# Attention layer of a graph network: the one-hot on ScalarE, queries and keys stored head by head, probabilities also in PSUM

## What was changed

The one-hot of a batch moves from VectorE, one comparison, to ScalarE: the targets are negated, `Abs` gives the distance of every node number from the target (8 activations with the target as bias), and `Relu(1 - distance)` gives the one-hot. ScalarE's order is shifted by a step for it. The queries and keys are stored by (h, d), so that the score reduction reads its 16 channels side by side; the values stay by (d, h). The exponential is computed twice, once into PSUM (in the bank of the maxima), where the product with the values reads it, and once into the tile for the sum as before.

```diff
--- before.py
+++ after.py
@@ -265,6 +265,7 @@
         bias_in = sb_in(nc, ctx, "bias_in", [P, 1])
         bias_in_wide = sb_in(nc, ctx, "bias_in_wide", [P, P])
         bias_qkv = sb_in(nc, ctx, "bias_qkv", [P, 3 * D])
+        bias_all = sb_in(nc, ctx, "bias_all", [P, 3 * D])
         x_in = sb_in(nc, ctx, "x_in", [P, 3, CHUNK])
         qkv = sb_in(nc, ctx, "qkv", [P, 3, 3, 3 * D])
         w_loaded, scaled, wide_ready = sem("w_loaded"), sem("scaled"), sem("wide_ready")
@@ -309,7 +310,7 @@
             pe.wait_ge(w_inT_ready, 1)
             nc.tensor.matmul(mem.bank[1][:, 0:3 * D], w_inT[:, :], w_qkv[:, :], start=True, stop=True)
             nc.tensor.matmul(mem.bank[2][:, 0:3 * D], bias_in_wide[:, :], w_qkv[:, :], start=True, stop=True).then_inc(w_all_ps, 1)
-            pe.wait_ge(w_all_ready, 2)
+            pe.wait_ge(w_all_ready, 6)
 
             def products(s, i, m, on):
                 pe.wait_ge(x_loaded[m], 16 * (i + 1))
@@ -331,15 +332,20 @@
             nc.vector.tensor_copy(w_inT[:, :], mem.bank[0][:, 0:D]).then_inc(w_inT_ready, 1)
             dve.wait_ge(scaled, 2)
             dve.wait_ge(w_all_ps, 1)
-            nc.vector.tensor_copy(w_all[:, :], mem.bank[1][:, 0:3 * D]).then_inc(w_all_ready, 1)
-            nc.vector.tensor_tensor(bias_qkv[:, :], bias_qkv[:, :], mem.bank[2][:, 0:3 * D], ALU.add).then_inc(w_all_ready, 1)
-            dve.wait_ge(w_all_ready, 2)
+            by_dim = lambda ap: ap[:, 0:2 * D].rearrange("p (t d h) -> p t h d", t=2, h=HEADS)
+            by_head = lambda ap: ap[:, 0:2 * D].rearrange("p (t h d) -> p t h d", t=2, h=HEADS)
+            for t in range(2):
+                nc.vector.tensor_copy(by_head(w_all)[:, t], by_dim(mem.bank[1])[:, t]).then_inc(w_all_ready, 1)
+                nc.vector.tensor_tensor(by_head(bias_all)[:, t], by_dim(bias_qkv)[:, t], by_dim(mem.bank[2])[:, t], ALU.add).then_inc(w_all_ready, 1)
+            nc.vector.tensor_copy(w_all[:, 2 * D:3 * D], mem.bank[1][:, 2 * D:3 * D]).then_inc(w_all_ready, 1)
+            nc.vector.tensor_tensor(bias_all[:, 2 * D:3 * D], bias_qkv[:, 2 * D:3 * D], mem.bank[2][:, 2 * D:3 * D], ALU.add).then_inc(w_all_ready, 1)
+            dve.wait_ge(w_all_ready, 6)
 
             def add_bias(s, i, m, on):
                 wait(dve, stored[m], 32 * i)
                 for k in range(3):
                     dve.wait_ge(qkv_ps_ready, s * 3 + k + 1)
-                    nc.vector.tensor_tensor(qkv[:, m, k, :], mem.bank[1 + k][:, 0:3 * D], bias_qkv[:, :],
+                    nc.vector.tensor_tensor(qkv[:, m, k, :], mem.bank[1 + k][:, 0:3 * D], bias_all[:, :],
                                             ALU.add).then_inc(qkv_ready, 1)
 
             pipeline(dve, CHUNKS, 0, 3, add_bias)
@@ -405,6 +411,10 @@
         gap = sb_in(nc, ctx, "gap", [HEADS, 1])
         alpha = sb_in(nc, ctx, "alpha", [HEADS, 1])
         ps_onehotT, ps_q, ps_score, ps_ref, ps_total, ps_win = mem.bank[0:2], mem.bank[2:4], *mem.bank[4:8]
+        ps_p = ps_ref[:, 128:192].rearrange("e (k h) -> e k h", h=HEADS)
+        targets = sb_in(nc, ctx, "targets", [P, 8])
+        away = sb_in(nc, ctx, "away", [P, 8, P])
+        targets_ready, away_ready = sem("targets_ready"), sem("away_ready")
         q_loaded = [sem(f"q_loaded{i}") for i in range(2)]
         resets_loaded = [sem(f"resets_loaded{i}") for i in range(2)]
 
@@ -482,7 +492,7 @@
                         if g == 0:
                             wait(dve, below_ready, s - 2)
                         nc.vector.tensor_reduce(score[:, m1 % 2, g * 32:g * 32 + 32],
-                                                prod[:, g, :].rearrange("e (k d h) -> e k h d", k=4, h=HEADS),
+                                                prod[:, g, :].rearrange("e (k h d) -> e k h d", k=4, h=HEADS),
                                                 AX.X, ALU.add).then_inc(score_ready, 1)
                 if on(4):
 
@@ -505,18 +515,14 @@
                             window = mem.den[:, bass.ds(bases[k], P)]
                             nc.vector.tensor_tensor(window, window, ps_win[0:HEADS + 1, P:2 * P], ALU.add).then_inc(added, 1)
                         dve.sem_inc(total_copied, 1)
-                if on(0):
-
-                    wait(dve, products_done, s - 3)
-                    mark_targets(nc, mem, mem.rel, onehot[:, 8 * m:8 * m + 8, :], s).then_inc(onehot_ready, 1)
                 if on(3):
 
                     b = s - 3
-                    dve.wait_ge(p_ready, b + 1)
+                    dve.wait_ge(p_ready, 2 * (b + 1))
                     wait(dve, products_done, b - 1)
                     for g in range(2):
                         slot = 8 * m3 + 4 * g
-                        p = pv[:, m3 % 2, 4 * g:4 * g + 4, D:D + HEADS].unsqueeze(2).to_broadcast([P, 4, DH, HEADS])
+                        p = ps_p[:, 4 * g:4 * g + 4, :].unsqueeze(2).to_broadcast([P, 4, DH, HEADS])
                         nc.vector.tensor_tensor(pv[:, m3 % 2, 4 * g:4 * g + 4, 0:D].rearrange("e k (d h) -> e k d h", h=HEADS),
                                                 kv[:, slot:slot + 4, D:2 * D].rearrange("e k (d h) -> e k d h", h=HEADS), p,
                                                 ALU.mult).then_inc(pv_ready, 1)
@@ -563,7 +569,7 @@
                     nc.vector.tensor_scalar(mem.den[0:HEADS, node], mem.den[0:HEADS, node], alpha[:, :], None, ALU.mult).then_inc(rescaled, 1)
                 if on(2):
                     dve.wait_ge(ref_ps, c + 1)
-                    wait(dve, p_ready, c)
+                    wait(dve, p_ready, 2 * c)
                     nc.vector.tensor_tensor(below[:, :], score[:, par, :], ps_ref[:, 0:64],
                                             ALU.subtract).then_inc(below_ready, 1)
 
@@ -673,30 +679,44 @@
         @block.scalar
         def _(act):
             def batch(s, i, m, on):
-                c, par = s - 2, (m - 2) % 4 % 2
-                if on(2):
+                c, par = s - 3, (m - 3) % 4 % 2
+                if on(3):
                     for g in range(2):
                         act.wait_ge(score_ps, 2 * c + g + 1)
                         if g == 0:
                             wait(act, ref_ps, c)
                             wait(act, gap_ready, c)
                         nc.scalar.copy(scan[:, g * 512:g * 512 + 512], ps_score[0:HEADS, :]).then_inc(scan_loaded, 1)
-                if on(0):
+                if on(1):
                     for g in range(2):
-                        q = 2 * s + g
+                        q = 2 * (s - 1) + g
                         act.wait_ge(onehotT_ps, q + 1)
                         wait(act, qe_ready, q - 1)
                         nc.scalar.copy(onehotT[:, g, :], ps_onehotT[g][:, :]).then_inc(onehotT_ready, 1)
-                if on(2):
+                if on(0):
+
+                    wait(act, away_ready, s)
+                    nc.scalar.mul(targets[:, :], mem.rel[:, bass.ds(8 * s, 8)], -1.0).then_inc(targets_ready, 1)
+                    act.wait_ge(targets_ready, s + 1)
+                    wait(act, onehot_ready, s)
+                    for k in range(8):
+                        last = nc.scalar.activation(away[:, k, :], mem.iota[:, :], ACT.Abs, bias=targets[:, k:k + 1])
+                    last.then_inc(away_ready, 1)
+                    act.wait_ge(away_ready, s + 1)
+                    wait(act, products_done, s - 3)
+                    nc.scalar.activation(onehot[:, 8 * m:8 * m + 8, :], away[:, :, :], ACT.Relu,
+                                         bias=1.0, scale=-1.0).then_inc(onehot_ready, 1)
+                if on(3):
                     act.wait_ge(gap_ready, c + 1)
                     wait(act, rescaled, c)
                     nc.scalar.activation(alpha[:, :], gap[:, :], ACT.Exp).then_inc(alpha_ready, 1)
                     act.wait_ge(below_ready, c + 1)
                     wait(act, products_done, c - 1)
-                    nc.scalar.activation(pv[:, par, :, D:D + HEADS], below[:, :].rearrange("e (k h) -> e k h", h=HEADS),
-                                         ACT.Exp).then_inc(p_ready, 1)
-
-            pipeline(act, BATCHES, 4, 4, batch)
+                    heads = below[:, :].rearrange("e (k h) -> e k h", h=HEADS)
+                    nc.scalar.activation(ps_p, heads, ACT.Exp).then_inc(p_ready, 1)
+                    nc.scalar.activation(pv[:, par, :, D:D + HEADS], heads, ACT.Exp).then_inc(p_ready, 1)
+
+            pipeline(act, BATCHES, 5, 4, batch)
 
 
 
```

## What the kernel has to compute

```python
h = X @ W_in + b_in
q = (h @ Wq + bq).reshape(N, DH, NH) * DH ** (-0.5)
k = (h @ Wk + bk).reshape(N, DH, NH)
v = (h @ Wv + bv).reshape(N, DH, NH)
score = jnp.einsum('edh,edh->eh', q[rows], k[cols])
m = jax.ops.segment_max(score, rows, num_segments=N)
p = jnp.exp(score - m[rows])
denom = jax.ops.segment_sum(p, rows, num_segments=N)
attn = p / denom[rows]
out = jax.ops.segment_sum(attn[:, None, :] * v[cols], rows, num_segments=N)
...
x = _layernorm(x + _L0_gnn_ref(x, src, dst, ...), axis=-1)
```

## Where the time went without the edit

| what | value |
|---|---|
| time, median of 3 runs | 11835.65 us (11827.82 to 11847.49) |
| profiled execution, from first to last instruction | 11828.6 us |
| of the span busy: TensorE, VectorE, ScalarE, GpSimd | 64%, 57%, 15%, 74% |
| 1000 to 2400 us (attention): TensorE, VectorE, ScalarE, GpSimd busy | 963.84, 1202.87, 272.04, 1080.12 us |
| mean granted clock of TensorE in that stretch | 0.83 of full speed |

### One profiled run, no edit

One profiled execution on the slowest core, in us unless ns is written; L12 is line 12 of the kernel. 1 busy time (PEld: TensorE's weight loads), 2 busy tenths in 40 slices (PEclk: granted clock), 3 DMA queues, 4 the chain that ended last, 5 costly groups with the idle time before them and its releaser, 6 DMA issues. The chain is left out here.

```text
span 11828.6 us, 151308 instructions
## 1 busy us (share of the span) xinstructions
PE 7558.6 (64%) x30901; PEld 5561.3 (47%) x30902; DVE 6694.8 (57%) x14319; ACT 1745.3 (15%) x4100; POOL 8706.9 (74%) x8330
## 2 busy tenths in 40 slices
PE   6666766666466666656666666566666656666665
PEld 4555655555333333335555555444444433444443
DVE  7888888888644444445666666433333333444444
ACT  0111111111333333321111111000000000000000
POOL 4777777777377777767777777677777767777776
PEclk8888888878555555557777777555555555555555
DMA  4333333323333333332333333222222222222222
GB/s 153 86 85 87 85 86 86 86 84 86 103 87 90 91 90 89 90 83 79 88 90 88 89 88 90 55 59 61 61 61 61 60 56 58 65 65 67 65 65 65
DMA packets 797147, 940.91 MB, mean 80 GB/s; under 512 B 341083, under 2 KB 579461, under 8 KB 796806
## 3 DMA queue, kind: packets, MB, share of 16 engines
q0 software_dynamic: 292864, 654.84, 20.8%
q1 hardware_dynamic: 437302, 250.89, 7.7%
q10 hardware_dynamic: 66640, 32.13, 0.9%
HBM read 845.16 MB, written 59.34 MB: 76 GB/s over the span
## 5 line engine op out<-in xcount | busy, mean ns | idle before, releaser
L364 POOL DMA_INDIRECT c_rows<-rows,idx x3328 | 3248.6, 976 | 1098.7 <-issue 956.6
L1098 PE MATMUL bank<-c_onehot,c_rows 128*128 128x128 f32 x6656 | 2610.5, 497 | 1587.8 <-DMA c_rows<-rows,idx 1428.7
L1060 DVE TENSOR_TENSOR acc<-acc,bank 128x128 f32 x4992 | 1442.6, 289 | 3682.2 <-PE bank L1098 3176.6
L1098 PEld LDWEIGHTS bank<-c_onehot,c_rows 128*128 128x128 f32 x6656 | 1664.3, 311 | 2541.5 <-DMA c_rows<-rows,idx 1952.5
L364 POOL DMA_INDIRECT kv<-kv_rows,idx x1664 | 2164.9, 1301 | 777.0 <-issue 492.6
L364 POOL DMA_INDIRECT w_rows<-rows,idx x1664 | 1630.7, 980 | 684.5 <-issue 505.9
L364 POOL DMA_INDIRECT m_rows<-rows,idx x1664 | 1650.6, 992 | 534.9 <-issue 474.8
L1098 PE MATMUL bank<-w_onehot,w_scaled 128*128 128x128 f32 x3328 | 1301.6, 500 | 837.0 <-ACT w_scaled L1074 793.7
L1098 PEld LDWEIGHTS bank<-w_onehot,w_scaled 128*128 128x128 f32 x3328 | 831.7, 311 | 1311.2 <-ACT w_scaled L1074 1259.6
L1191 PE MATMUL bank<-ident,m_rows 128*128 128x128 f32 x1664 | 470.5, 328 | 741.0 <-DMA m_rows<-rows,idx 737.8
L1074 ACT ACTIVATE w_scaled<-w_rows,w_weight 128x128 f32<-128x128 f32 x1664 | 666.7, 401 | 1437.5 <-DMA w_rows<-rows,idx 1021.3
(11 more groups left out here) (174 smaller groups left out, 7574.4 us busy)
## 6 DMA issues: line engine op xcount, KB each, us to landing
w_a<-in_attr SPq DMA_DIRECT2D x208, 256.0 KB
m_resets<-start_pos SPq DMA_DIRECT2D x208, 256.0 KB
c_rows<-rows,idx POOLq DMA_INDIRECT x3328, 2.5
kv<-kv_rows,idx POOLq DMA_INDIRECT x1664, 3.0
w_rows<-rows,idx POOLq DMA_INDIRECT x1664, 2.5
m_rows<-rows,idx POOLq DMA_INDIRECT x1664, 2.5
idx<-in_src_tiles SPq DMA_DIRECT2D x1040, 4.0 KB
q_win<-q_rows SPq DMA_DIRECT2D x208, 64.0 KB
```

What stands on the lines that cost most here:

```text
L364: pool.indirect_dma_start(ring[:, slot, :], None, table, bass.IndirectOffsetOnAxis(ap=mem.idx[:, slot:slot + 1], axis=0)).then_inc(mem.gat ...
L1060: nc.vector.tensor_tensor(window, window, mem.bank[bank][:, k % 4 * P:(k % 4 + 1) * P], ALU.add).then_inc(added, 1)
L1098: nc.tensor.matmul(mem.bank[bank][:, k % 4 * P:(k % 4 + 1) * P], source, onehot[:, m % 2, k, :], start=True, stop=True).then_inc(sums_read ...
```

## Forecast, written ahead of the run

It took a loop through ScalarE and TensorE, not VectorE alone, to bound attention: the link less the slack added 0.18 us per batch, 37 us in the stage, plus about 15 us for ScalarE's longer loop, giving 11,885 us, range 11,710 to 12,060.

## Timing with the edit

New time over old: 1.0085, so slower.

The changed kernel takes 11,940.5 us (11,922.2 to 11,960.4, 4 runs) beside 11,833.5 us of the kernel before (11,827.8 to 11,847.5, 4 runs): ratio 1.0085, 95% interval 1.0071 to 1.0099, so 84 to 117 us slower. The profiled execution spans 11,958.6 us, that of before 11,828.6.

The account below looks back on a forecast made before the run.

Parts of the forecast that it names:

- VectorE's relief: Attention, VectorE: one-hot (1.22 us) and about 0.77 us of score reductions go, 1.99 us per batch; period not expected to fall by it.
- The link: Attention, products to score transposes: rectifier about 1.05 us, alpha 0.20, semaphores some 0.12, together 1.37 us added per batch.
- The slack: Attention, end of second score copy to forward scan: 2.93, 0.30, 0.60 and 0.93 us, 4.76 us to give over four batches.
- The forecast sum: Attention loop: four batches add 5.48 us and have 4.76 to give, +0.72, or 0.18 per batch, 37 us in the stage.
- The 15 us for ScalarE's jump: Attention, ScalarE's longer loop: its jump, before hidden in idle time, no longer is; adds about 15 us.
- The other way that was named: Attention: rectifier or products end sooner, loop falls to some 12.9 us, kernel takes about 11,700 us; faster was given 0.33.

## Afterwards

### Why the prediction was right, and where its sum was off

**The main cause.** Moving the one-hot to ScalarE made the loop of attention longer, although it took work from the busiest engine. The rectifier that completes the one-hot overwrites a buffer that the products of an earlier batch read, so it waits for them; alpha stands behind it in ScalarE's order, and TensorE needs alpha, for the matmul that expands it, before it transposes the scores for the forward scan. TensorE waited 1.32 us per batch for alpha, before the change never. With the rectifier put behind alpha and the exponentials, all work kept, the kernel took 11,782 us instead of 11,940, faster than the 11,847 of before beside it, and the period of a batch fell from 13.98 to 13.02 us. That is the cause shown, for the part of the loss that lies in attention.

**VectorE's relief.** The prediction said that VectorE would shed 1.99 us a batch and that the period would not fall by it. VectorE shed 1.85 (11.7 to 9.8 us busy) and spent the time waiting: 1.24 us a batch ahead of the forward scan for ScalarE's copies, and 1.50 instead of 0.49 ahead of its copy of the total for the expanding matmul. The relief was of use in one batch of four, the one behind the jump of VectorE's loop, whose period fell from 15.80 to 14.26 us; those of the three others rose by 0.84 to 1.37. The Trainium skill ("Perfetto Trace Analysis", section "Optimizing Scalar/DVE Operations") says that moving some work of a saturated VectorE to ScalarE may make sense. Here VectorE was 86% busy and ScalarE 19%, and the advice held only once the order was right: 11,940 us in one order, 11,782 in the other, and 11,835 with the one-hot back on VectorE and the other parts kept.

**The link, forecast 1.37 us.** The link is what the change puts between the end of the products and the score transposes: rectifier, alpha and their semaphores. The rectifier was forecast at 1.05 us and took 1.056, alpha at 0.20 and took 0.19; from the end of the products to the expanding matmul the loop grew by 1.39. The prediction left out that TensorE's score transposes then begin 0.66 us after the start of the expanding matmul instead of 0.41: the link is 1.64.

**The slack, forecast 1.19 us, all given back.** Slack is the time between the end of the second score copy and the forward scan, which the link may use up before it costs anything. This is the term that was mis-sized most. The prediction added up four batches, 2.93, 0.30, 0.60 and 0.93 us, as one turn of the loop. The batch with 0.60 comes ahead of that turn's jump; the fourth behind it has 0.04, since its second copy ends at 1543.69 us:

```profile
1543.12 0.57 ACT L683 COPY scan<-bank 8x512 f32<-8x512 f32 x1 [1.19 <-PE bank L583]
...
1543.73 2.34 DVE L529 TENSOR_TENSOR_SCAN scan<-resets,carry,scan 8x1024 f32<-8x1024 bf16 x1
```

With it the same sum gives 0.32 us per batch instead of 0.18. The mean over 175 batches was 1.01 us, and 0.85 of it was used up, since 0.16 remains. Adding the slack of four batches into one pool also held only because VectorE had less to do, so that the batch behind the jump could become shorter. In the kernel before with the wait for the products added to alpha, and VectorE's work unchanged, that batch kept 2.35 us of slack while the others ran short, and the kernel took 11,900.0 us beside 11,849.4.

**Terms that were not in the sum.** The products ran in 2.69 us instead of 3.24, the score transposes and copies in 2.93 instead of 2.74. The products and the transposes follow the granted clock; two stretches of the changed kernel with four score transposes each (window, its length, busy time of TensorE, its weight load, VectorE, ScalarE and GpSimd, then the granted clock, the DMA share and GB/s):

```profile
1506.00:1507.10 1.10, 1.01 (x4) 0.38 (x4) 1.01 (x3) 0.00 (x0) 0.95 (x1) 0.50 0.38 119
...
1552.05:1552.70 0.65, 0.60 (x4) 0.26 (x4) 0.65 (x3) 0.01 (x1) 0.00 (x0) 1.00 0.04 13
```

At 0.50 (1.2 GHz) they take 1.01 us, at 1.00 (2.4 GHz) 0.60. The mean from 300 to 2700 us fell from 0.83 to 0.80, but the products on the path met the higher level more often than before: they ran at it from start to end, in 2.14 us, in 109 of 171 batches, before in 30 of 175. Together these two segments give back 0.36 us a batch, so the clock is not what lengthened the loop. In all the period grew by 0.44 us where 0.18 was forecast, 71 to 100 us in the stage instead of 37.

**What was luck.** The forecast sum was +1.37 - 1.19 = +0.18 us a batch. With the 0.36 us that the products and scores gave back it would have been -0.18, a faster kernel. The sign came out because the link was larger by 0.27 and the slack smaller by 0.34 than forecast. The mechanism was right; that the direction was right too is in part luck.

**Two more terms of the forecast time.** The 15 us for ScalarE's jump to the start of its loop have no counterpart: all 200 of ScalarE's score copies between 1000 and 2400 us wait for TensorE, those behind a jump too. And about 35 us came from the last two layers, which were taken as untouched: 53 gathers of the last layer took over 1.5 us beside VectorE's one-hot comparison there, in the kernel before on the same chip 13. What makes them fall together is open. So the 11,885 us forecast were 55 us short.

**The other way that was named.** The rival was that rectifier or products end sooner, that the loop falls to 12.9 us and the kernel takes about 11,700. The products did end sooner, 2.69 us instead of 3.24, and the loop still grew. With the rectifier behind alpha it was 13.02 us.

**The other two parts.** Storage by head and the probabilities in PSUM, without the one-hot's move, left the kernel where it was (11,835.4 us beside 11,846.8, ratio 0.9993, 0.9983 to 1.0004) though attention's period fell from 13.54 to 13.28 us; the one-hot's move alone cost 1.56% (12,027.0 us). The wait for the products alone, with no rectifier and no work moved, cost 0.43%, more than the nothing expected of it.

### What to carry to other kernels

Work moved to an idle engine takes that engine's place in the order, and whatever stands behind it inherits its waits: look for what must wait for a buffer to come free, and put it behind the small results that another engine needs next. Measure slack over the whole stage and on every way that leads to the next step, not over one turn of one loop, and ask whether slack in one batch can pay for another. Relief of an engine at 86% gains little if a loop through three engines, here TensorE, ScalarE and VectorE, closes at nearly the same period.

### What the runs showed of the hardware

A reduction of 128x512 float32 elements over 16 values that lie 32 bytes apart took 1068 ns, over 16 adjacent ones 681. The Trainium skill ("SBUF — State Buffer", section "Door 1: The DMA port swizzle") states that SBUF has lines of 16 bytes and that an access that crosses to a new one pays for it; the trace agrees, 387 ns for 512 elements, though no run here parts the lines from another cost of the stride.

The one-hot is dearer on ScalarE: eight activations in 2.44 us, the rectifier in 1.06 and the negation in 0.21, where VectorE's one comparison took 1.22.

GpSimd issues a gather of the last layer in 0.94 us in the mean when VectorE is not at its 128x1024 one-hot comparison (none of some 1,300 such gathers in each kernel took over 1.2 us), and in up to 2.0 us when the gather begins just behind the start of one (58 in the changed kernel, 1.85 us in the mean).

VectorE's stall behind its loop's jump stays, 3.48 us in the mean before and 3.46 changed, with no engine named as its cause; the changed kernel hides most of it, since the slack there fell from 2.84 to 0.35 us.
